# Score products in two groups of two around the value products, in an attention and feed-forward block

## The diff under test

The function scores(s) is cut into scores_a(s), with the two products into pb0, and scores_b(s), with the two into pb1. In the loop scores_a(s + 1) now stands ahead of values(s - 1), and scores_b(s + 1) behind it, where all four stood. scores_a waits for the exponential of pb0 (exp_a) and no longer for that of pb1; scores_b waits for exp_b as before. The program of ACT is the same.

```diff
-        def scores(s):
+        def scores_a(s):
             n, j = s // 8, s % 8
             if j == 0:
                 t.wait_ge(sm(f"qkv_in{n % 2}"), 80 * (n // 2 + 1))
             if s:
-                t.wait_ge(sm("exp_b"), s)
+                t.wait_ge(sm("exp_a"), s)
             k, q, ks = kk[n % 2], qq[n % 2], slice(128 * j, 128 * (j + 1))
             t.matmul(pb0[:, 0:512], k[0:32, ks], q[0:32, :], start=True, stop=True, tile_position=(0, 0))
             t.matmul(pb0[:, 512:1024], k[64:96, ks], q[64:96, :], start=True, stop=True, tile_position=(64, 0)).then_inc(sm("sc_a"), 1)
+
+        def scores_b(s):
+            n, j = s // 8, s % 8
+            if s:
+                t.wait_ge(sm("exp_b"), s)
+            k, q, ks = kk[n % 2], qq[n % 2], slice(128 * j, 128 * (j + 1))
             t.matmul(pb1[:, 0:512], k[32:64, ks], q[32:64, :], start=True, stop=True, tile_position=(32, 0))
             t.matmul(pb1[:, 512:1024], k[96:128, ks], q[96:128, :], start=True, stop=True, tile_position=(96, 0)).then_inc(sm("sc_b"), 1)
...
-        scores(0)
+        scores_a(0)
+        scores_b(0)
         for s in range(last_step + 1):
             todo = fill.get(s, [])
             if todo:
                 piece(todo[0])
+            if s + 1 < NSTEP:
+                scores_a(s + 1)
             if 1 <= s <= NSTEP:
                 values(s - 1)
             if s + 1 < NSTEP:
-                scores(s + 1)
+                scores_b(s + 1)
             for key in todo[1:]:
                 piece(key)
```

## The computation

```python
scores = jnp.einsum('bhqd,bhkd->bhqk', q, k)          # 32 heads of 32, two to a pair
probs = jax.nn.softmax(scores.astype(jnp.float32), axis=-1)
probs = probs.reshape(b, H, 2, s, s)
w = probs[:, :, 0] - lam * probs[:, :, 1]
attn = jnp.einsum('bhqk,bhkd->bhqd', w, v)            # v has 64 columns to a pair
...
x = x + ga * (normalized attn) @ Wo
h = _layernorm(x) * (1 + cb) + sb
x = x + gb * bitlinear(silu(bitlinear(h, w_gate)) * bitlinear(h, w_up), w_down)
```

## Where the time went without the edit

| what | value |
|---|---|
| time, median of 3 runs (lowest to highest) | 2471.56 us (2436.26 to 2517.01) |
| profiled execution: time, span of its slowest core | 2437.98 us, 2436.4 us |
| PE, DVE, ACT busy, share of the span | 71%, 61%, 54% |
| score products in 600 to 900 us; granted PE clock there | 99 steps; 0.55 |
| score products in 1200 to 1500 us; granted PE clock there | 94 steps; 0.90 |
| PE's wait for eB ahead of the scores, 600 to 880 us | 113.4 us in 82 times |
| PE's wait for eB ahead of the scores, 1000 to 2050 us | 113.3 us in 96 times |
| ACT's wait ahead of eA, 1000 to 2050 us | 265.4 us in 312 times |
| DVE's share of busy time, 600 to 900 us | 163.42 us of 300 |

### Its profile

How to read it: one execution, slowest core, us unless ns; L and a number is a source line. 1 busy time by engine, 2 the same in 40 slices (tenths; PEclk the granted TensorE clock), 3 DMA queues, 4 the chain that set the end, 5 groups by cost and what they waited for, 6 DMA issues and landing times.

```text
span 2435.7 us, 43714 instructions; the slowest of 8 cores (2417.8 to 2436.4 us)
## 1 busy us (share of the span) xinstructions
PE 1717.3 (71%) x15144; PEld 877.6 (36%) x15144; DVE 1492.4 (61%) x2726; ACT 1322.6 (54%) x1391; POOL 484.0 (20%) x547
## 2 busy tenths in 40 slices
PE   2455885555555756778779788886887887568958
PEld 1122332333333433344434344443444443133413
DVE  4332784554643678965665655568474566867882
ACT  3232565767766655577757677776667775001100
POOL 3122562222221112210221001004101010300030
PEclk8778997555555758999779899997998999689979
DMA  9869985455557644521424312233342231352203
GB/s 203 163 83 176 268 271 163 146 186 167 159 162 208 189 114 160 187 96 61 103 66 129 91 40 64 80 76 76 115 104 64 58 107 26 68 138 74 70 1 112
DMA packets 128630, 293.81 MB, mean 121 GB/s; under 512 B 14748, under 2 KB 51868, under 8 KB 119968
## 3 DMA queue, kind: packets, MB, share of 16 engines
q0 software_dynamic: 55344, 190.86, 28.3%
q1 hardware_dynamic: 73072, 100.17, 16.0%
HBM read 276.21 MB, written 42.02 MB: 131 GB/s over the span
## 4 chain that ended last, share of the span: by engine, by line
PE 40%; issue 20%; DVE 18%; ACT 11%; DMA 8%; POOL 2%; DVEq 1%; SPq 0%; ACTq 0%; POOLq 0%
ACT eB L971 9%; PE pm L807 7%; PE pb L770 7%; PE pv L807 6%; DMA wmb<-wmod 4%; PE pvz L786 4%; PE pm L821 3%; PE pv L821 3%; DVE qtmp L1382 2%; PE pv L847 1%; DVE wqn L1071 1%; DVE prod L1386 1%; PE pm L847 1%; DMA qd<-qo 1%; PE pb L737 1%
## 5 line engine op out<-in xcount | busy, mean ns | idle before, releaser
L969 ACT ACTIVATE eA<-pb,mneg 128x1024 bf16<-128x1024 f32 x512 | 570.3, 1114 | 447.4 <-PE pb L771 447.4
L971 ACT ACTIVATE eB<-pb,mneg 128x1024 bf16<-128x1024 f32 x512 | 566.7, 1107 | 0.0
L770 PE MATMUL pb<-qq,kk 32*128 32x512 bf16 x512 | 233.6, 456 | 363.5 <-ACT eB L971 336.3
L807 PE MATMUL pv<-xqt,wob 128*128 128x512 bf16 x1032 | 272.7, 396 | 25.9 <-DVE xqt L1313 11.8
L807 PE MATMUL pm<-xqt,wob 128*128 128x512 bf16 x1016 | 265.2, 392 | 24.6 <-DVE prod L1337 12.9
L786 PEld LDWEIGHTS pvz<-vv,eA 128*128 128x128 bf16 x4096 | 214.7, 110 | 184.8 <-issue 121.6
L786 PE MATMUL pvz<-vv,eA 128*128 128x65 bf16 x4096 | 251.9, 213 | 23.7 <-DVE nrm L1169 23.3
L980 ACT ACTIVATE th<-gs 128x512 f32<-128x512 f32 x128 | 80.5, 629 | 320.2 <-DVE gs L1326 320.2
L786 PE MATMUL pvz<-vv,eB 128*128 128x65 bf16 x4096 | 252.7, 214 | 0.0
L771 PE MATMUL pb<-qq,kk 32*128 32x512 bf16 x512 | 241.5, 472 | 0.0
L773 PE MATMUL pb<-qq,kk 32*128 32x512 bf16 x512 | 241.5, 472 | 0.0
(11 more groups left out here) (224 smaller groups left out, 2803.7 us busy)
## 6 DMA issues: line engine op xcount, KB each, us to landing
wfp<-wd POOLq DMA_DIRECT2D x32, 1024.0 KB, 6.1
vv<-vd SPq DMA_DIRECT2D x64, 260.0 KB, 3.2
xt<-x SPq DMA_DIRECT2D x8, 2048.0 KB, 12.6
xt<-wg POOLq DMA_DIRECT2D x16, 1024.0 KB, 9.8
xt<-wu POOLq DMA_DIRECT2D x16, 1024.0 KB, 7.2
kk<-kd SPq DMA_DIRECT2D x128, 128.0 KB, 2.6
wfp<-wg POOLq DMA_DIRECT2D x16, 1024.0 KB, 6.3
wfp<-wu POOLq DMA_DIRECT2D x16, 1024.0 KB, 6.8
```

What stands on the lines that cost most here:

```text
L770: t.matmul(pb0[:, 0:512], k[0:32, ks], q[0:32, :], start=True, stop=True, tile_position=(0, 0))
L807: ins = t.matmul(b[:, :], w[:, 512 * kc + 128 * (ic % 4):512 * kc + 128 * (ic % 4 + 1)], xqt[kc][:], start=(kc == 0), stop=(kc == 7))
L969: s_.activation(eA[s % 2][:], pb0[:], AF.Exp, scale=float(SCAL), bias=mneg[:, 2 * p:2 * p + 1]).then_inc(sm("exp_a"), 1)
L971: s_.activation(eB[s % 2][:], pb1[:], AF.Exp, scale=float(SCAL), bias=mneg[:, 2 * p + 1:2 * p + 2]).then_inc(sm("exp_b"), 1)
```

## On the chip

New time over old: 1.0178, so slower.

The changed kernel takes 2477.88 us (median of 4 runs, 2474.79 to 2481.86). Its time over that of the kernel before is 1.0178, with a 95% interval of 1.0151 to 1.0205, so it is slower by some 1.8%. The medians alone (2453.91 us before, of 4 runs) give a smaller loss, since two of the 4 runs before were slow ones, which the ratio leaves out.

A forecast was written before the change was run, and what follows sets the result against it. It took a PE-ACT loop to bound steps where the change acts, with PE nearly full in later two-piece steps. A 55 us loss against gains of 40 and 30 us gave about -15 on 2471: 2455 us, range 2370 to 2530.

The forecast's parts named there:

- the second group of score products in steps where PE is already full: Later two-piece steps at 2.4 GHz: two groups hold PE 0.2 to 0.3 us longer; about 230 steps lose 55 us.
- The loop through the buffer of eA: Steps without pieces, 1.2 GHz: eA waits for value products behind the first scores; 3.01 against 3.02 us, at most 0.1 gained.
- The gain in the steps with one piece or none: Later steps, mostly at 2.4 GHz: new loop some 2.4 us against 2.80; about 100 steps win 0.4 us, 40 us.
- the 30 us credited to the clock: Shorter idle times of PE should keep the clock up in some stretches, put at 30 us gained.
- The way to a slower kernel that I named: PE limits nearly all later 380 steps, second group costs 0.32 us: about 120 us added, near 2590; slower by over 2%: 0.23.
- the 2471 us from which I subtracted: Time of the whole kernel before the change, to which the forecast applied its sum of about -15 us.

## Review

### Why the prediction was wrong

I forecast 2455 us, a gain of about 15 us, and the kernel got slower by 1.8%. Most of the steps of the argument held, but two did not, a gain from the clock and waits for DVE that were left out, and they turned the sign. In what follows a step of the kernel is full if PE has in it eight or more products of the output projection or the feed-forward part, light if it has fewer; 59 of the 511 steps, which took over 4 us in one of the kernels, are counted apart as long.

- **The main cause of the slower kernel is the second group of score products in steps where PE is already full.** Four products on four row tiles pass side by side in 0.32 us; two groups of two take 0.32 us each. A full step went from 2.81 to 3.07 us (medians), and the 200 full steps took 49 us more. With the split alone, and the value products and all waits as before, the full steps took 3.07 us and the kernel 1.0221 of the time before; with one group in the steps that have two pieces, or one of eight products, and the new order elsewhere they were back at 2.81 us and the kernel at 1.0021. I had put this loss at 55 us (230 steps, 0.2 to 0.3 us each): right in kind and nearly in size.
- **The loop through the buffer of eA was foreseen, and it is there.** I expected that eA would wait for the value products that now stand between its scores and itself, so that steps without pieces would stay near 3.01 us at 1.2 GHz. They went from 3.02 to 2.96 us. With a third buffer for eA and eB, which removes that wait, steps without pieces in the first 128 had a median of 2.26 us, and the kernel was faster than before, 2408.8 us, 0.9887 of it. That wait is why the change gained little in light steps, but not why the kernel lost time: the full steps stayed at 3.07 us without it.
- **The gain in the steps with one piece or none was put at 40 us and measured 34 us.** At 2.4 GHz such a step did fall as forecast, from 2.81 to 2.35 us (estimate 2.4), but in some 65 to 70 steps and not 100; the other light steps run at 1.2 GHz, where only some 0.07 us is to be had.
- **The step that failed first was the 30 us credited to the clock.** I argued that a PE with shorter idle times would be granted the full clock more often. The mean granted clock hardly moved, from 0.804 to 0.809 on the cores before to 0.809 to 0.814 after; of the time of all steps 688 us ran at 1.2 GHz, where it had been 699 us (means of three cores); and between 600 and 700 us the clock stayed at 0.50 although PE was busy 71.4 us of the 100 and not 54.0. Nothing in the rows had supported the figure, and without it the same sum gives 15 us more and not 15 us less.
- **The second failure was an omission: the long steps, in which PE waits above all for DVE, were in no term of the sum.** They took 23 us more in the changed kernel. About 10 us of that are the second group in the 38 of them that have eight or more products (an estimate, 38 times 0.26 us); the idle time of PE that DVE ended in them rose by 4 us, from 92.8 to 96.7 us; the rest is open. With the new order in light steps only, they took 26 us more, that idle time rose to 109.0 us, and the 24 us saved in the light steps were gone. At the first layer-norm chain the changed kernel came 2.2 us early, waited longer for DVE and left 0.1 us early.

Put together: 49 us in the full steps, plus 23 us in the long ones, minus 34 us in the light ones, is the 38.6 us that the steps grew; I had 55 - 40 - 30 us. The way to a slower kernel that I named, a second group of 0.32 us with PE as the limit, was the one that came, in 238 steps, 38 of them long, and not in 380. That the measured 2477.88 us lies only 23 us from my 2455 us is luck: the 2471 us from which I subtracted was itself too high, as thirteen further runs of the kernel before had a median of 2437.48 us. That waits for DVE give a gain back is shown at one place and by the sums with the new order in light steps only; how much of the 23 us they are in the changed kernel is not shown.

### What to carry to other kernels

Products on different row tiles are cheap only while they are issued together: before such a group is cut in two, count an extra pass for each step (here 0.32 us, of which 0.26 us were left in the step) and charge it to the steps where TensorE has no idle time, not to the average step. Before an engine is released earlier, follow every wait of what it feeds: here the next exponential still hung on a buffer that was freed behind the early products, and with a third buffer the earlier release paid (2408.8 us), although the full steps still had their loss. A third buffer together with one group in the full steps was not run. The idle time in front of an instruction and the name of its releaser don't tell what it costs: ACT had 468 us of idle time ahead of eA, ended by the value products, and with that wait gone the full steps were no shorter; it had only kept the gain in the light steps small.

### What the runs showed of the hardware

Two score products on two row tiles hold PE as long as four on four tiles: 0.32 us at 2.4 GHz, where a product of the same 512 columns on the whole array takes 0.22 us in a row of four (1621.58 to 1622.45 us). The 0.10 us above that come where the small tiles give way to the whole array: the weight loads behind the scores show a gap of 0.23 us at 2.4 GHz and 0.44 us at 1.2 GHz, where PE waits for no engine. That the change of tiles is what costs them was not tested by itself. The Trainium skill, TensorEngine Tiling (Array Packing), Key Properties, says that different tiles can load weights and multiply in parallel, and that "Changing tiling mode (not just tile) drains the TensorE". The traces agree with the first by the four products side by side in 0.32 us, and with the second by the gap of 0.23 us behind each group of scores at 2.4 GHz.
